# Strassen's algorithm for the second product, in two sweeps over halves of K

**Profile.** The page is one execution under the profiler, slowest core; times in us unless marked ns, Lnnn a source line. Parts: engine busy times, 40 slices in busy tenths (PEclk is TensorE's granted clock), DMA queues, the critical chain, the costliest instruction groups (busy, mean ns, idle before and its releaser), DMA issues.

```text
span 954.3 us, 12290 instructions
## 1 busy us (share of the span) xinstructions
PE 933.0 (98%) x5182; PEld 496.2 (52%) x5182; DVE 472.7 (50%) x1022; ACT 231.1 (24%) x192; POOL 16.6 (2%) x40
## 2 busy tenths in 40 slices
PE   3999999999999999999999999999999999999998
PEld 1444444444455555555555555555555555555554
DVE  6684666787786725344351625343342615343322
ACT  5975777675650100000000000000000000000000
POOL 0001000010000000000000000000000000000000
PEclk9999999999999999999999999999999999999999
DMA  8999987679974422222223222222223222121211
GB/s 344 421 392 397 384 316 288 242 260 311 291 199 133 133 89 45 89 45 89 54 80 94 75 98 45 89 45 89 45 89 89 67 66 45 45 45 45 45 45 45
DMA packets 89497, 138.40 MB, mean 145 GB/s; under 512 B 74352, under 2 KB 74496, under 8 KB 75136
## 3 DMA queue, kind: packets, MB, share of 16 engines
q1 hardware_dynamic: 83504, 95.88, 32.1%
q0 software_dynamic: 3488, 24.92, 6.7%
q10 hardware_dynamic: 2448, 16.78, 4.3%
HBM read 90.38 MB, written 29.37 MB: 125 GB/s over the span
## 4 chain that ended last, share of the span: by engine, by line
PE 96%; ACT 2%; DVE 1%; DMA 1%; issue 0%; SPq 0%; ACTq 0%
PE bank L1099 71%; PE bank L1038 22%; PE bank L1108 1%; PE bank L1015 1%; ACT arena L446 1%; DMA rows<-in_x 1%; DVE bn L635 0%; ACT rows_T L434 0%; ACT halves L416 0%; DVE arena L706 0%; SPq L291 0%; PE bank L1114 0%; DVE ln L639 0%; ACT ln L410 0%; DVE rows L815 0%
## 5 line engine op out<-in xcount | busy, mean ns | idle before, releaser
L1099 PE MATMUL bank<-arena,rows_T 128*128 128x416 f16 (+1 forms) x3840 | 683.0, 339 | 0.0
L1099 PEld LDWEIGHTS bank<-arena,rows_T 128*128 128x128 f16 x3840 | 372.6, 97 | 304.5
L1038 PE MATMUL bank<-arena,rows_T 128*128 128x512 bf16 x1024 | 224.8, 381 | 2.0 <-DVE arena L706 2.0
L1038 PEld LDWEIGHTS bank<-arena,rows_T 128*128 128x128 bf16 x1024 | 99.7, 98 | 121.0 <-issue 4.3
L815 DVE SCALAR_TENSOR_TENSOR rows<-bank,derived,rows 128x416 f32<-128x416 f32 (+2 forms) x80 | 49.7, 639 | 210.5 <-PE bank L1099 210.5
L482 ACT ACTIVATE z_stack_T<-bank 96x128 f16<-96x128 f16 x16 | 4.4, 273 | 553.7 <-PE bank L1114 553.7
L635 DVE BATCH_NORM_STATS2 bn<-rows 128x6 f32<-128x512 f32 x124 | 76.7, 678 | 6.3 <-DMA rows<-in_x 6.3
L755 DVE SCALAR_TENSOR_TENSOR route<-bank,derived,scal 128x4 f32<-128x4 f32 x16 | 3.5, 221 | 109.1 <-PE bank L1099 109.0
L696 DVE SCALAR_TENSOR_TENSOR rows<-bank,derived,rows 128x512 f32<-128x512 f32 x60 | 44.7, 747 | 24.8 <-PE bank L1038 24.5
L823 DVE SCALAR_TENSOR_TENSOR rows<-bank,z_back_scale,rows 128x512 f32<-128x512 f32 x64 | 45.1, 746 | 10.0 <-PE bank L1108 6.0
L734 DVE SCALAR_TENSOR_TENSOR halves<-normed,ln,halves 128x2048 f16<-128x2048 f32 x14 | 32.9, 2351 | 29.0 <-ACT halves L476 29.0
(11 more groups left out here) (104 smaller groups left out, 283.4 us busy)
## 6 DMA issues: line engine op xcount, KB each, us to landing
arena<-in_ctx SPq DMA_DIRECT2D x22, 1024.0 KB, 15.1
stage<-in_w SPq DMA_DIRECT2D x17, 1042.0 KB, 5.8
out<-rows ACTq DMA_DIRECT2D x15, 1024.0 KB, 3.9
h_scratch<-rows POOLq DMA_DIRECT2D x11, 1024.0 KB, 9.1
rows<-h_scratch SPq DMA_DIRECT2D x11, 1024.0 KB, 4.8
stage<-in_ctx SPq DMA_DIRECT2D x10, 1024.0 KB, 9.3
rows<-in_x POOLq DMA_DIRECT2D x10, 1024.0 KB, 9.1
normed<-in_w SPq DMA_DIRECT2D x7, 1042.0 KB, 5.9
```

The lines of the kernel that those rows point to most:

```text
L1038: mm = mmul(bk, q1T[:, t % 4, kt, :], Q(b, n, kt), start=(kt == 0), stop=(kt == KT - 1 and not slow), skip_group_check=True)
L1099: mm = mmul(bank[c][:, 0:b - a], YT[:, s % 2, yh, kt, :], W(kt, wh, a, b), start=(first and kt == kts[0] and yh == 0 and wh == 0), stop=(k ...
```

**Starting point.**

- median of 3 runs: 954.33 us (953.86 to 954.78)
- span of the profiled execution: 954.3 us, 12290 instructions
- PE (TensorE matmul) busy: 933.0 us, 98% of the span, 5182 matmuls
- PEld (TensorE weight load) busy: 496.2 us, 52%
- DVE (VectorE) busy: 472.7 us, 50%, 1022 instructions
- ACT (ScalarE) busy: 231.1 us, 24%
- POOL (GpSimd) busy: 16.6 us, 2%, 40 instructions
- DMA: 138.40 MB, mean 145 GB/s

**Reference program.**

```python
q1 = fake_quant(layernorm(x), x1_scale, x1_zp)      # 8-bit levels
q2 = fake_quant(ctx_4096, x2_scale, x2_zp)          # 2048 x 2048 for each of 2 batches
h = x + tanh(g_xattn) * (q1 @ q2)
y = layernorm(h)
top1 = argmax(y @ gate_w.T + expert_bias)           # one of 4 experts
z = y @ lora_A[e].T                                 # rank 8, e = top1
out = h + tanh(g_ffn) * (y @ W_up.T + z @ lora_B[e].T)
```

**Modification.** The second product is done for pairs of row tiles by a seven-product form of Strassen's algorithm with partial sums (blocks: the two tiles as rows, two blocks of 512 of K, two blocks of 512 output columns). K is cut into halves of 1024, done in two sweeps over the 8 pairs: `u` 0 to 7 is the first half of K, `u` 8 to 15 the second. `g` 0 and 1 are the two sets of output columns, and the 36 extra columns ride on four of the seven products of `g` 0. The first sweep stores its sums in DRAM (`half_sums`) and the second loads them again. The seven weight pieces of the first sweep are made in SBUF at the end of stage 1 and the start of stage 2; those of the second are made during the first sweep, parked in DRAM (`b_pieces`) and fetched when the last pair of the first sweep has used the old ones. Each product writes two banks of 238 to 274 columns, with three float16 products over four blocks of K. VectorE adds every product from its banks to one quadrant of the pair's rows and makes the row sums of the next pair (`piece_low`); the weight sums for `g` 0 of the first sweep are VectorE's (`w_combine`), all others GpSimd's (`combine`). ScalarE takes over most of the layernorm sums. Routing is done for two tiles at once, in the second sweep.

```diff
+    HC = D // 2
+    C0 = 512
+    NX = C0 + EXT
+    CE = NX // 2
+    KP = 4
+    PIECES = 7
+    PAIRS = TILES // 2
+    WIDE = (NX, C0)
+    WC = (2 * (NX + C0), 4 * C0)
+    WITH_EXT = (0, 1, 3, 6)
...
+    YS = 2.0 ** 8
...
+    c_t = nc.dram_tensor("half_sums", (TILES, P, D), F32).ap()
+    b_d = [nc.dram_tensor(f"b_pieces{g}", (P, PIECES, KP, 2 * WIDE[g]), F16).ap() for g in range(2)]
...
-        def W(kt, half, a=0, b=WC):
-            return arena[:, (2 * kt + half) * WC + a:(2 * kt + half) * WC + b]
+        set0 = arena[:, 0:PIECES * KP * 2 * NX].rearrange("p (j k h c) -> p j k h c", j=PIECES, k=KP, h=2)
+        set1 = arena[:, G1:G1 + PIECES * KP * 2 * C0].rearrange("p (k j h c) -> p k j h c", k=KP, j=PIECES, h=2)
+        STEPS = ((0, 3), (5, 5), (1, 4), (2, 6))
...
+        def combos(w):
+            g = (w // 4) % 2
+            B, N = raw[LOADS[made_from(w)][1]][:, 0:WC[g]], WIDE[g]
+            front = B[:, 0:2 * N].rearrange("p (g c) -> p g c", g=2)[:, :, 0:C0]
+            right = B.rearrange("p (g c) -> p g c", g=2)[:, :, N:N + C0]
+            low = B[:, WC[g] // 2:WC[g] // 2 + N]
+            return ((front, right, front), (B[:, 0:C0], B[:, WC[g] - C0:WC[g]], B[:, 0:C0]),
+                    (low, low, B[:, 0:N]))
...
+        SEQ = [(0, 0), (1, 0), (0, 1), (1, 1)] + [(u, g) for u in range(2, 2 * PAIRS) for g in range(2)]
+        LAST = PIECES * len(SEQ)
+        def base(u):
+            return 4 * PIECES + 2 * PIECES * (u - 2)
+        def at(u, g, j):
+            return PIECES * SEQ.index((u, g)) + j
+        def piece_at(gs):
+            for u in range(1, 2 * PAIRS):
+                for j in range(PIECES):
+                    s = 2 + j if u == 1 else (3 * PIECES + j if u == 2 else base(u - 1) + (5, 6, 7, 8, 10, 11, 12)[j])
+                    if s == gs:
+                        return PIECES * u + j
...
+            def w_fetch(g, j):
+                sp.wait_ge(s_pr, rd(at(PAIRS - 1, g, j), 1))
+                for i in range(2):
+                    sp.wait_ge(s_bo[i], 16 * 8 * (g + 1))
+                if g == 0:
+                    dst = arena[:, j * KP * 2 * NX:(j + 1) * KP * 2 * NX].rearrange("p (k c) -> p k c", k=KP)
+                else:
+                    dst = set1[:, :, j, :, :].rearrange("p k h c -> p k (h c)")
+                if (g, j) == (0, 5):
+                    sp.dma_start(dst.rearrange("p k (h c) -> p (k h) c", h=2)[:, :, 0:C0],
+                                 b_d[g][:, j].rearrange("p k (h c) -> p (k h) c", h=2)[:, :, 0:C0]).then_inc(
+                                     s_bq[g][j], 16)
+                else:
+                    sp.dma_start(dst, b_d[g][:, j]).then_inc(s_bq[g][j], 16)
...
+            def combine(w, first, end):
+                for i in range(first, end):
+                    dst, a, b = combos(w)[i]
+                    pool.wait_ge(s_wl, 4 * w + (2 if i == 0 else 3))
+                    pool.wait_ge(s_wq, 3 * (w - 4) + i)
+                    nc.gpsimd.tensor_tensor(dst, a, b, ALU.subtract).then_inc(s_wq, 1)
+            def park(w, i):
+                first, second = STEPS[i]
+                g, kp = (w // 4) % 2, w % 4
+                pool.wait_ge(s_wl, 4 * w + i + 1)
+                if i == 1:
+                    nc.gpsimd.dma_start(b_d[g][:, first, kp, :].rearrange("p (h c) -> p h c", h=2)[:, :, 0:C0],
+                                        BO(g, i)[:, 0, :, 0:C0]).then_inc(s_bo[1], 16)
+                else:
+                    nc.gpsimd.dma_start(b_d[g][:, first:second + 1:second - first, kp, :],
+                                        BO(g, i).rearrange("p j h c -> p j (h c)")).then_inc(s_bo[i % 2], 16)
...
+            for gs in range(LAST):
+                if gs == 25:
+                    top(2)
+                if gs == 37:
+                    top(3)
+                for w, i in made_at(gs):
+                    if i == 1:
+                        combine(w, 0, 1)
+                    if i == 2:
+                        combine(w, 1, 3)
...
+            def piece_low(q):
+                dve.wait_ge(s_ph, q + 1)
+                v.tensor_tensor(HB(q)[:, C0:2 * C0], piece_source(q), HB(q)[:, 0:C0], ALU.subtract).then_inc(s_pl, 1)
+                u, j = q // PIECES, q % PIECES
+                T1a, T1b, T2a, T2b = (YB(u)[:, i * C0:(i + 1) * C0] for i in range(4))
+                if j in (0, 1, 3):
+                    dve.wait_ge(s_pl, q + 1)
+                if j == 0:
+                    dve.wait_ge(s_norm, 2 * (u + 1))
+                    v.tensor_tensor(T1a, T1a, T2a, ALU.subtract).then_inc(s_ps, 1)
+                    dve.wait_ge(s_ps, 4 * u + 1)
+                    v.tensor_tensor(T2a, T2a, T2b, ALU.add).then_inc(s_ps, 1)
+                elif j == 1:
+                    dve.wait_ge(s_ps, 4 * u + 2)
+                    v.tensor_tensor(T2a, T2b, T1a, ALU.subtract).then_inc(s_ps, 1)
+                elif j == 3:
+                    dve.wait_ge(s_ps, 4 * u + 3)
+                    v.tensor_tensor(T1b, T1b, T2a, ALU.subtract).then_inc(s_ps, 1)
...
+            def w_combine(w, first, end):
+                for i in range(first, end):
+                    dst, a, b = combos(w)[i]
+                    dve.wait_ge(s_wl, 4 * w + (2 if i == 0 else 3))
+                    dve.wait_ge(s_wt, 3 * w + i)
+                    v.tensor_tensor(dst, a, b, ALU.subtract).then_inc(s_wt, 1)
+            def w_step1(w):
+                w_low(w, 0)
+                w_low(w, 1)
+                w_combine(w, 0, 1)
+            def w_step2(w):
+                w_low(w, 2)
+                w_combine(w, 1, 3)
+            def w_step3(w):
+                w_low(w, 3)
...
+            def route(p):
+                base = LINKS * p
+                G = EX[:, :, 0:E]
+                Z = EX[:, :, E:EXT]
...
+            def product_out(gs):
+                (u, g), j = SEQ[gs // PIECES], gs % PIECES
+                t, h = QUAD[j]
+                for c in range(2):
+                    dve.wait_ge(s_pr, rd(gs, c))
+                    if j == 0 and g == 0 and c == 0:
+                        if u < 2:
+                            dve.wait_ge(*stored(tile_of(u, 0)))
+                            dve.wait_ge(*stored(tile_of(u, 1)))
+                        else:
+                            dve.wait_ge(*rows_loaded(u))
+                        if u < PAIRS:
+                            dve.wait_ge(s_norm, 2 * (u + 1))
+                    a, b = cols(g, c)
+                    b = min(b, C0)
+                    xs = RB(u, t)[:, h * HC + g * C0 + a:h * HC + g * C0 + b]
+                    src = bank[role(gs, c)]
+                    if g == 0 and c == 1 and j in EX_J:
+                        e = src[:, b - a:b - a + EXT]
+                        EE = EX[:, :, :] if u >= PAIRS else EH[:, u]
+                        if j == 0:
+                            ext_part(EE[:, 0, :], e, None, None)
+                        elif j == 1:
+                            ext_part(EE[:, 1, :], e, EE[:, 0, :], ALU.subtract)
+                        elif j == 3:
+                            ext_part(EE[:, 0, :], e, EE[:, 0, :], ALU.add)
+                        else:
+                            ext_part(EE[:, 1, :], e, EE[:, 1, :], ALU.add)
+                        assert seen["ex"] == ex(u, j)
+                    dve.wait_ge(s_rd, seen["rd"])
+                    dve.wait_ge(s_el, seen["el"])
+                    seen["rd"] += 1
+                    v.scalar_tensor_tensor(out=xs, in0=src[:, 0:b - a], scalar=gs_[:, 2 * (u // PAIRS) + g:2 * (u // PAIRS) + g + 1],
+                                           in1=xs, op0=ALU.mult, op1=ALU.add).then_inc(s_rd, 1)
+                    assert seen["rd"] == rd(gs, c)
...
+            def ext_whole(u):
+                dve.wait_ge(s_ex, seen["ex"])
+                v.tensor_scalar(EX[:, :, :], EX[:, :, :], sc2[:, 2:3], None, ALU.mult).then_inc(s_ex, 1)
+                dve.wait_ge(s_ex, seen["ex"] + 1)
+                v.scalar_tensor_tensor(out=EX[:, :, :], in0=EH[:, u - PAIRS], scalar=sc2[:, 0:1], in1=EX[:, :, :],
+                                       op0=ALU.mult, op1=ALU.add).then_inc(s_ex, 1)
+                seen["ex"] += 2
+            def delta(u, i):
+                n = 8 * (u - PAIRS) + i
+                dve.wait_ge(s_dl, n + 1)
+                dve.wait_ge(s_gl, u - PAIRS + 1)
+                dve.wait_ge(s_rd, seen["rd"])
+                dve.wait_ge(s_el, seen["el"])
+                seen["el"] += 1
+                t, a = i // 4, (i % 4) * C0
+                xs = RB(u, t)[:, a:a + C0]
+                v.scalar_tensor_tensor(out=xs, in0=bank[LB[i % 2]][:, :], scalar=gl[:, u - PAIRS, t:t + 1], in1=xs,
                                        op0=ALU.mult, op1=ALU.add).then_inc(s_el, 1)
...
+                    product_out(gs - 1)
+                (u, g), k = SEQ[gs // PIECES], gs % PIECES
+                for n in range(2, PAIRS):
+                    if stats_at(n, "mean") == gs:
```

(164 more changed lines are left out.)

904 lines of the change are left out of this document (494 added, 410 removed).

**After the run.** The kernel now needs 9.5% more time.

The changed kernel takes 1044.58 us as the median of 3 runs (1040.95 to 1048.57), against 954.33 us before: 1.0946 times as long, with a 95% interval of 1.0905 to 1.0988. Slower was the side that the prediction gave 0.13.

The account below looks back on a forecast made before the run. TensorE was taken to bound stage 2. From 954.3 us, minus 64 for matmuls, plus 20 routing, 8 entry and 4 exchange and tail, the sum was 922 us; predicted 920 us, between 896 and 950, with 0.85 for faster.

Parts of the forecast that it names:

- TensorE bounds stage 2: In stage 2 TensorE is busy all 400 us of the window at full clock, VectorE 159 us; saved matmul time counts in full.
- The matmuls gain about 64 us: Second product in stage 2: 3840 matmuls taking 689 us become 5376 shorter ones taking 620 to 630 us.
- The old matmul carries 5.8 ns beyond its columns: Per-matmul cost at 2.4 GHz: 5.8 ns beyond columns gives 616 us for the new matmuls, the transposes' 17 ns gives 676.
- Routing gives back 20 us: Second sweep: routing and outputs need about 8 us against 5.5 us covered by two products, 2.5 us for each of 8 pairs.
- VectorE's time: Second sweep: outputs, LoRA outputs, row sums and routing take VectorE about 32 of 39 us per pair, close but fitting.
- The entry costs 8 us: Entry into stage 2: VectorE, ScalarE and GpSimd pass the first sweep's last weights among them, put at 8 us.
- The exchange of weights and the tail cost 4 us: Exchange of weights between the sweeps, together with the kernel's tail, put at 4 us.
- slow rival: VectorE's queue waiting on GpSimd and ScalarE mid-sweep stops TensorE 45 us, matmuls gain only 13 us: 985 us; slower 0.13.

Follow-up runs that it names:

- run 28: Not a label, 28 counts products; the run meant kept the second sweep's loads, parking stores and fetches without the making, against the kernel after: 1004.51 us.

**Why the prediction was wrong.**

**The main cause.** The kernel became 90 us slower because weight pieces are loaded, made, parked and fetched while the products run, and the outputs of the products stand in VectorE's in-order queue behind that work; the fetches also hold up row loads and transposes in SyncE's queue. With the second sweep's weights left out the kernel took 936.6 us, and with the first sweep's late pieces (for its second set of output columns, made at the end of stage 1 and during the first products) left out as well 917.3 us, where the change as made takes 1044.6 and the kernel before 954.3. The second product is now 224 products, 32 steps of seven; by stretches of them, the change as made against the 917.3 us run (profiled spans):

| products | what goes on beside them | after | without the weight work | lost |
|---|---|---|---|---|
| 0 to 20 | late pieces of the first sweep | 89.6 us | 66.6 us | 23.0 us |
| 21 to 41 | loads to find the second sweep's scale | 82.0 us | 63.4 us | 18.6 us |
| 42 to 97 | making and parking | 207.1 us | 150.4 us | 56.7 us |
| 98 to 125 | fetching | 110.4 us | 78.4 us | 32.0 us |
| 126 to 223 | nothing | 294.1 us | 293.1 us | 1.0 us |

Of these 131 us, TensorE's busy time accounts for 37 (660.4 against 622.9 us over the five stretches: the same matmuls, but after a wait at the 1.2 GHz level) and idle time for the other 94.

**How the making costs 57 us.** One block of K has 8 products, about 21.5 us, for a chain on one raw buffer: load, ScalarE's high half, VectorE's low half, GpSimd's sum, a second round of these, and parking stores from two buffers, each of which must land before its buffer is written again. The steps alone, without transfers, lost 21 us (171.0 us for products 42 to 97); with the loads back 29 (179.2 us); with the parking 57. The same transfers without the steps lost 3 (153.2 us), at a DMA share of 0.99. So neither the traffic nor the steps alone make the loss, but the chain of both, whose waits stand in the queue that also frees the banks. ScalarE's list of waits in the kernel after, from 264 to 700 us (us in total, times, longest), names the legs, and VectorE's shows where they end up. L758 and L1132 are the high and low halves of weight pieces, L625 GpSimd's sums, L738 the sums for the scale, L809 and L1066 the halves of row pieces:

```profile
ACT arena L758 <- POOL raw L625: 54.7, 11, 12.2
ACT arena L758 <- DMA b_pieces<-arena: 37.7, 7, 11.1
ACT raw L738 <- DMA raw<-in_w: 32.7, 5, 12.1
ACT arena L758 <- DMA raw<-in_w: 21.9, 3, 9.4
```

```profile
DVE arena L1132 <- ACT arena L758: 70.8, 26, 9.2
DVE halves L1066 <- ACT halves L809: 29.8, 16, 6.7
```

ScalarE waits for GpSimd's sums, for parking stores and for loads; VectorE waits for ScalarE. The loads for the scale cost products 21 to 41 their 19 us in the same way: there ScalarE waited 32.5 us for them and VectorE 36.6 us for ScalarE, and with the sums kept but the loads left out the stretch took 66.3 us. The Trainium skill, TensorE: Matmul & The Clock Gate, section "Architectural detail", says that the queues of ScalarE and VectorE are strict first-in, first-out. The trace agrees: at 476 us VectorE stood for 4.61 us at a weight step with the outputs of a product behind it.

**Point by point.**

- *TensorE bounds stage 2, and matmul time saved counts unless a new wait takes it back.* Right as a condition, and the condition is where it failed.
- *The matmuls gain about 64 us.* Right in kind, somewhat under-sized. Added up by the trace from each matmul's start to the next one's (or to its own end, where TensorE waits), they take 676.6 us before, 603.8 in the 917.3 us run and 641.5 in the kernel as changed: 72.8 us gained, of which 37.7 are given back to the lower clock. The busy sums of the profile's groups are longer, 683.0, 616.2 (472.4 + 143.8) and 653.0 us (492.3 + 160.7).
- *The old matmul carries 5.8 ns beyond its columns, and short ones may carry up to 17.* Neither does. Before, 225 matmuls of 416 and 418 columns take 39.65 us to the start of what follows (258.91 to 298.56 below), 176.2 ns each, about 2.5 beyond the columns; in the kernel after, 24 of 256 columns take 2.62 us (819.28 to 821.90), 109.2 ns each: 106.7 for the columns and 2.5 beyond. The prediction divided a group's busy time by its count, and that time holds ends of matmuls that lie over the start of the next group; the 70 ns of the short transposes are of the same kind, as from start to start their median is 56 ns.
- *Routing gives back 20 us.* Over-sized. In the pair shown below the wait after routing leaves TensorE idle for 0.88 us, and over 294 us of the second sweep, with seven pairs, TensorE waits 7.7 us in all for VectorE. VectorE's time was rightly found to fit: 206.96 of 294.1 us.
- *The entry costs 8 us.* Mis-sized. Products 0 to 20 take 89.6 us, where 56 later ones without weight work take 150.4, which is 56.4 for 21: so 33 us, of which 23 go with the weight work.
- *The exchange of weights and the tail cost 4 us.* Mis-sized. The fetches cost 32 us, and without fetches, but with loads and making, the stretch took 79.1 us. SyncE issues fetches, transposes and row loads in the program's order, and with the fetches it fell behind: transposes of row pieces went out up to 16.1 us after VectorE had made the pieces, against at most 3.4 us without fetches, and row loads for the second sweep 70.6 us after those of the pair before (642.32 and 712.89 below), against 37.7. TensorE waited 5.29 us for one of these transposes, and ScalarE, which scales the rows for the pieces (L794), 28.5 us for the rows, 19 of them before the load was issued. The DMA engines were full as well (a share of 0.98), and a single transpose took SyncE up to 8.18 us to issue; no run parts the full engines from the order in SyncE's queue, as none issued the rows ahead of the fetches.
- *Weight work in the middle of the first sweep: no term at all.* This is the step that failed most. The prediction counted VectorE's work in the second sweep and found that it fits, but did not walk the chain of one weight block in the first against the 8 products given to it, nor price the loads that find its scale: 57 and 19 us. Its slow rival did name VectorE's queue waiting on GpSimd and ScalarE, at 45 us; it belonged in the sum. The rival's 985 us (954.3 - 13 + 45) also leave out the 32 us that the forecast itself gave back.

The row loads of the second sweep and TensorE's wait for a transpose, in the timeline of the kernel after (by the trace that transpose landed at 709.27):

```profile
642.32 1.00 SPq L540 DMA_DIRECT2D raw<-h_scratch  x2
...
709.37 6.97 PE L1612 MATMUL bank<-arena,rows_T 128*128 128x274 f16 x48 [5.29 <-issue]
...
712.89 0.98 SPq L540 DMA_DIRECT2D raw<-h_scratch  x2
...
722.15 2.37 ACT L794 ACTIVATE raw<-raw,y_bias,y_scale 128x1024 f32<-128x1024 f32 x2 [28.50 <-DMA raw<-h_scratch]
```

For the matmul and routing points, two rows from the timeline of TensorE before, and two after (L1576 is a LoRA product):

```profile
258.91 39.81 PE L1099 MATMUL bank<-arena,rows_T 128*128 128x416 f16 x225
298.56 0.22 PE L1114 MATMUL bank<-ident_h,z_stack 128*96 128x128 f16 x1
```

```profile
819.28 2.78 PE L1612 MATMUL bank<-arena,rows_T 128*128 128x256 f16 x24 [0.88 <-DVE rows L1261]
821.90 0.60 PE L1576 MATMUL bank<-arena 96*128 96x512 f16 x2
```

and the list of TensorE's waits in the kernel after, from 752.6 us to the end (L1283 adds LoRA products to the rows):

```profile
PE bank L1612 <- DVE rows L1261: 5.6, 7, 0.9
PE bank L1576 <- DVE rows L1283: 1.7, 7, 0.4
PE bank L1576 <- DVE raw L1283: 0.4, 2, 0.2
```

So the predicted 920 us is close to what the kernel takes without weight work beside the products (917.3 us), and the terms missing from the sum are that work's waits. The closeness is partly luck: in that run the matmuls gain 9 us more than predicted, routing costs less than its 20 us, and about 10 us of waits stay in the first seven products. What stays open: those 10 us, and whether outputs placed ahead of the weight steps in VectorE's queue, a second raw buffer or more parking buffers would free the first sweep; none of these was tried.

**What to carry to other kernels.**

When an in-order queue both frees the banks and takes part in a side job, add up the longest chain of that side job (each load, step, hand-off and store that must land before a buffer is used again) and compare it with the time it is given; busy shares did not show it here (VectorE at 62% in the bad stretch, 70% in the good one). The algorithm saved an eighth of the columns, but its derived weights, made on the way, cost more in waits than that. When a transfer is late, look at when it was issued and what stood ahead of it, and not only at how full the DMA engines are. And price a wait at more than its length: here 94 us of idle time came with 37 us of matmuls at the lower clock.

**What the runs showed of the hardware.**

- Full DMA engines alone did not slow the products: with the second sweep's weight loads and parking stores running but no steps of making, at a share of 0.99 and 284 GB/s, 56 products took 153.2 us against 150.4 without that traffic. During the fetches of the same run 28 products took 123.7 us against 78.4; there the rows of the next pairs and their transposes came late.
- After a wait of 5.58 us the next 24 matmuls took 5.05 us instead of 2.78, and the granted clock averaged 0.85 to 0.90 over the stretches with waits, between the 1.2 and 2.4 GHz levels. The Trainium skill, TensorE: Matmul & The Clock Gate, section "HAM oscillation", tells of a kernel whose waits for data put each K tile back to the half rate. The traces agree: here the lower clock cost 37 of 131 us.
- A subtraction of two 128x1024 float32 operands took GpSimd 2.39 us and VectorE 1.23 us, a ratio of 1.9. The Trainium skill, GPSIMD Engine Reference, section "Engine selection", puts two-input operations at about twice VectorE's time; the traces agree.
- Matmuls of 256 columns, each with a weight load of its own, came 109.2 ns apart, 2.5 ns beyond their columns, as did those of 416 and 418 columns at 176.2 ns: the weight loads, 97 to 104 ns in the profile, were hidden at both lengths. The Trainium skill, TensorE: Matmul & The Clock Gate, section "Wait — 56ns, not 53.3ns?", states a fixed cost of about 2.5 ns for each matmul at full clock, and the trace agrees.
